# Attention weights transposed on TensorE, values laid out by DMA, one inverse root a unit, and PSUM operands on VectorE

**Trace summary.** One profiled execution on the slowest core, in us unless ns is written; L12 is line 12 of the kernel. 1 busy time (PEld: TensorE's weight loads), 2 busy tenths in 40 slices (PEclk: granted clock), 3 DMA queues, 4 the chain that ended last, 5 costly groups with the idle time before them and its releaser, 6 DMA issues.

```text
span 796.5 us, 14198 instructions; the slowest of 8 cores (790.0 to 796.5 us)
## 1 busy us (share of the span) xinstructions
PE 584.0 (73%) x4828; PEld 399.1 (50%) x4828; DVE 650.2 (82%) x1601; ACT 533.4 (67%) x1060; POOL 324.9 (41%) x258
## 2 busy tenths in 40 slices
PE   5756777778877967966868768867877786678656
PEld 3333545545654744643734635745665454446345
DVE  2489998998899899895346797999899989999962
ACT  1236876796778769664565568668767967877671
POOL 6156434634553464450001452464355346434600
PEclk9979999899789799897878888898888999999965
DMA  9201030030120120110210210210310401100000
GB/s 268 94 1 54 2 104 32 9 126 1 53 81 1 57 78 2 53 54 0 82 53 1 81 54 1 68 68 2 86 49 1 134 1 53 29 1 1 1 5 4
DMA packets 6120, 36.77 MB, mean 46 GB/s; under 512 B 672, under 2 KB 928, under 8 KB 2592
## 3 DMA queue, kind: packets, MB, share of 16 engines
q1 hardware_dynamic: 6048, 35.86, 14.2%
HBM read 35.73 MB, written 0.13 MB: 45 GB/s over the span
## 4 chain that ended last, share of the span: by engine, by line
DVE 43%; PE 33%; issue 17%; ACT 5%; DMA 1%; POOL 0%; DVEq 0%; SPq 0%; ACTq 0%; POOLq 0%
DVE rn_t L916 8%; PE sc L450 6%; DVE rn_g L913 5%; DVE rot L934 4%; PE mm L498 4%; DVE rstd L843 3%; DVE ssq L891 3%; PE mm L523 3%; PE mm L512 3%; DVE sums L964 3%; DVE rn L920 2%; PE pj L402 2%; DVE nvt L840 2%; PE pv L512 2%; PE sc L477 2%
## 5 line engine op out<-in xcount | busy, mean ns | idle before, releaser
L1187 POOL TENSOR_TENSOR cosp<-raw,tabs 128x512 f32<-128x512 f32 x96 | 138.6, 1452 | 308.3 <-ACT raw L650 308.3
L1203 POOL TENSOR_TENSOR rot<-rot,rn 128x512 f32<-128x512 f32 x96 | 99.5, 1046 | 70.6 <-DVE rn L920 37.7
L402 PE MATMUL pj<-attn_w,x_in 128*128 128x512 f32 x192 | 103.0, 662 | 23.4 <-issue 14.6
L1195 POOL TENSOR_TENSOR rot<-rot,cosp 128x512 f32<-128x512 f32 x48 | 74.1, 1543 | 48.9 <-DVE rot L934 48.9
L680 ACT ACTIVATE qT<-tp 128x512 f32<-128x512 f32 x52 | 31.1, 598 | 92.7 <-PE tp L425 92.7
L701 ACT ACTIVATE dense<-prT 32x256 f32<-32x256 f32 x208 | 85.7, 412 | 7.4 <-DVE prT L992 5.2
L916 DVE TENSOR_TENSOR rn_t<-rn_g,rn 128x16 f32<-128x16 f32 x144 | 82.6, 574 | 2.5
L425 PE MATMUL tp<-early_sb,rot 128*128 128x128 f32 x416 | 69.8, 298 | 18.4 <-POOL rot L1203 18.3
L412 PE MATMUL pj<-attn_w,x_in 128*128 128x512 f32 x96 | 55.1, 657 | 36.6 <-ACT sq L661 36.6
L498 PE MATMUL mm<-oT,attn_w 128*128 128x128 f32 x416 | 78.9, 367 | 3.7 <-ACT oT L722 3.7
L498 PEld LDWEIGHTS mm<-oT,attn_w 128*128 128x128 f32 x416 | 73.0, 272 | 8.0 <-ACT oT L722 5.9
(11 more groups left out here) (139 smaller groups left out, 1150.6 us busy)
## 6 DMA issues: line engine op xcount, KB each, us to landing
attn_w<-attn_w SPq DMA_DIRECT2D x26, 1024.0 KB, 4.9
ffn_w<-ffn_w SPq DMA_DIRECT2D x12, 533.0 KB, 4.2
late_sb<-late SPq DMA_DIRECT2D x1, 1547.5 KB, 9.3
early_sb<-early SPq DMA_DIRECT2D x1, 321.0 KB, 3.2
out<-out_sb SPq DMA_DIRECT2D x2, 64.0 KB, 1.7
```

Of the source, the lines that this page charges most:

```text
L402: pe.matmul(pj[j % 2][:, :], x, w_qk(layer)[:, j * 512:(j + 1) * 512], start=True, stop=True).then_inc(pj_filled, 1)
L1187: pool.tensor_tensor(by_head(cosp[:, cols]), by_head(raw[:, cols]), tab.unsqueeze(1).to_broadcast([128, HALF, DH]), ALU.mult).then_inc(cos ...
L1195: pool.tensor_tensor(rot[:, cols], rot[:, cols], cosp[:, cols], ALU.add).then_inc(added[j], 1)
L1203: pool.tensor_tensor(q, q, rn[:, j * HALF:(j + 1) * HALF].unsqueeze(2).to_broadcast([128, HALF, DH]), ALU.mult).then_inc(rot_done, 1)
```

**Old kernel.**

| | value |
|---|---|
| median of 3 runs | 797.83 us (797.51 to 798.71) |
| profiled execution, time | 798.33 us |
| its span on the slowest core | 796.5 us |
| VectorE (DVE) busy | 650.2 us, 82% |
| TensorE matmul (PE) busy | 584.0 us, 73% |
| ScalarE (ACT) busy | 533.4 us, 67% |
| GpSimd (POOL) busy | 324.9 us, 41% |
| mean granted TensorE clock, 8 cores | 0.881 to 0.898 |
| VectorE, all Q/K root operations (L901, L798 on `rn`, L913, L916, L920) | 199.1 us in 24 units |
| ScalarE, placing weights (L701, L711, L714) | 161.0 us in 26 units |
| DMA of 64 KB from `out_sb`, issue to landing | 1.7 us |

**Computes.**

```python
x = x + linear_attention(layernorm(x))
x = x + stack(layernorm(x))              # DEPTH = 6 layers of attention and feed-forward
x = x + window_attention(layernorm(x))   # one gated attention layer, no rotary turn
x = x + stack(layernorm(x))              # the same 6 layers and weights again

def stack(x):
    for i in range(DEPTH):
        q, k, v = split(shift_tokens(x) @ Wqkv[i])     # 16 heads of 64 each
        q, k = l2norm(q) * q_scale, l2norm(k) * k_scale
        q = q * cos * scale + rotate_half(q) * sin * scale
        k = k * cos / scale + rotate_half(k) * sin / scale
        # windows of 32 queries; the keys of a window are its own 32 and the 32 before
        attn = softmax(where(mask, -big, (q @ k.T) * 8.0))
        x = (attn @ v) @ Wo[i] + x
        a, gate = split(layernorm(shift_tokens(x)) @ W1[i] + b1[i])
        x = (a * gelu(gate)) @ W2[i] + b2[i] + x
    return x
```

**Modification.**

- Weights: `dve.transpose` of 32x32 blocks and ScalarE's `place_own` and `place_before` go. TensorE transposes four 128x128 blocks per half into the bank `sc[b]`, and ScalarE copies the bank to `prT` (`take_weights`).
- Values: `v` is one unit's buffer. 14 DMAs a unit, 64 KB each (two more of 64 KB when the tile is the first), lay `v` out as `v_ctx`, so that partitions 0 to 63 and 64 to 127 hold the 64 keys of each window. `values` makes 64 matmuls a unit of 64 rows by 64 columns against 32 columns, in place of 16 of 128x64 against 128 columns (and 16 small ones in the second tile).
- Root: one inverse root over 32 columns a unit, of 11 operations, in place of two over 16 columns with 11 operations each (12 counting both `rn_g` and `rn` of a step). Its sums and intermediate values lie in the PSUM bank `tp[0]`; `nvt` of the layer norm lies in `pv`.
- The sine product reads the projection bank `pj` in place of `raw`, and it is what frees the bank; the squares are taken from `raw`. The reciprocal of the weight sums is written to `sc[b]`, and the normalisation reads it there.
- The order of instructions on every engine is changed, and so is the order of DMAs on SyncE.

```diff
+        v = sb("v", [128, 2, INNER // 2])
+        v_ctx = sb("v_ctx", [128, TILES, WINS, INNER // 2])
+        prT = sb("prT", [128, HP, 128])
...
+        pv_var, nvt, pv_spread = pv[:, 0:1], pv[:, 1:2], pv[:, 128:256]
+        root_sum, root_g, root_t = (tp[0][:, i * 2 * H:(i + 1) * 2 * H] for i in range(3))
...
+            def spread_v(n, e):
+                t, src = n % TILES, v[:, e, :]
+                sp.wait_ge(v_drained, 2 * n + e + 1)
+                if e == 0:
+                    wait(sp, pv_filled, 2 * (n - 1))
+                own, before = slice(DH * e + WIN, DH * (e + 1)), slice(DH * e, DH * e + WIN)
+                for w in range(WINS):
+                    r = slice(w * WIN, (w + 1) * WIN)
+                    sp.dma_start(v_ctx[own, t, w, :], src[r]).then_inc(v_spread[n % 2], 16)
+                    if w + 1 < WINS:
+                        sp.dma_start(v_ctx[before, t, w + 1, :], src[r]).then_inc(v_spread[n % 2], 16)
...
+            def transpose_weights(m, b):          # TensorE
+                pe.wait_ge(p_normed[b], m + 1)
+                for i in range(4):
+                    c = (4 * b + i) * 128
+                    last = pe.transpose(sc[b][:, i * 128:(i + 1) * 128], pr[:, c:c + 128], ident)
+                last.then_inc(prT_filled, 1)
...
             def values(m, b):
+                pe.wait_ge(v_spread[m % 2], 16 * 2 * (2 * WINS - 1) * (m // 2 + 1))
+                if t:
+                    pe.wait_ge(v_crossed, 16 * 2 * (m // 2 + 1))
+                pe.wait_ge(prT_set, 2 * m + b + 1)
...
-                for h in heads:
-                    o, hv = at(h)
-                    last = pe.matmul(o, vl[:, t, hv], dense[:, h, :], start=(h - heads[0] < 2), stop=(t == 0),
-                                     skip_group_check=True)
...
+                for c in range(4 * b, 4 * b + 4):
+                    for w in range(WINS):
+                        for e in range(2):
+                            r, at = slice(DH * e, DH * (e + 1)), c % 4 * 128 + w * WIN
+                            last = pe.matmul(to[r, at:at + WIN], v_ctx[r, t, w, c * DH:(c + 1) * DH],
+                                             prT[r, c, w * WIN:(w + 1) * WIN], start=True, stop=True,
+                                             skip_group_check=True)
...
             for step in STEPS:                     # TensorE
+                scores(step - 2, 0)
                 ffn_hidden(step - 3, 1)
...
                 project_qk(step - 1, 1)
+                transpose_weights(step - 2, 0)
...
                 project_qk(step - 1, 3)
-                project_v(step - 1, 0)
+                transpose_weights(step - 2, 1)
                 values(step - 2, 0)
                 values(step - 2, 1)
+                scores_mask(step - 1, 0)
                 out_proj(step - 2, 0)
                 out_proj(step - 2, 1)
+                project_v(step - 1, 0)
+                mid_centre(step - 2)
+                scores_mask(step - 1, 1)
+                mid_var(step - 2)
                 transpose_qk(step - 1, 0)
...
-                act.activation(sq[:, j * 512:(j + 1) * 512], pj[j % 2][:, :], ACT.Square).then_inc(pj_drained, 1)
+                act.activation(sq[:, cols], raw[:, cols], ACT.Square).then_inc(squared, 1)
...
-            def place_own(m, b):
+            def take_weights(m, b):                # ScalarE
+                act.wait_ge(prT_filled, 2 * m + b + 1)
                 wait(act, pv_filled, 2 * (m - 1) + b + 1)
+                act.activation(prT[:, 4 * b:4 * b + 4, :], sc[b][:, :].rearrange("p (c t) -> p c t", c=4),
+                               ACT.Copy).then_inc(prT_set, 1)
...
+            def qk_root(n, i):                     # VectorE, i = 0, 1, 2
...
+                dve.tensor_tensor(root_g, root_sum, rn[:, :], ALU.mult).then_inc(rn_steps, 1)
+                dve.wait_ge(rn_steps, at + 1)
+                dve.tensor_tensor(root_t, root_g, rn[:, :], ALU.mult).then_inc(rn_steps, 1)
+                dve.wait_ge(rn_steps, at + 2)
+                dve.scalar_tensor_tensor(out=rn[:, :], in0=root_t, scalar=ROUND_LESS[i], in1=rn[:, :],
+                                         op0=ALU.subtract, op1=ALU.mult).then_inc(rn_steps, 1)
...
-                            for a in (raw, rot))
+                            for a in (pj[j % 2][:, :], rot[:, j * 512:(j + 1) * 512]))
...
+                dve.reciprocal(sc[b][:, 0:HALF], sums[:, hs]).then_inc(rs_done, 1)
...
             for step in STEPS:                     # VectorE
+                between_stacks(step - 3, 5)
+                sum_squares(step - 1, 1)
+                sum_squares(step - 1, 2)
+                sum_squares(step - 1, 3)
                 turn_sin(step - 1, 2)
+                qk_root_guess(step - 1)
+                qk_root(step - 1, 0)
+                qk_root(step - 1, 1)
                 between_stacks(step - 3, 6)
                 turn_add(step - 1, 1)
+                qk_root(step - 1, 2)
+                turn_sin(step - 1, 3)
+                add_attention(step - 2)
+                mid_root(step - 2, 0)
+                turn_add(step - 1, 3)
...
                 weight_sums(step - 1, 0)
                 invert_sums(step - 1, 0)
+                normalise(step - 1, 0)
+                turn_sin(step, 0)
+                weight_sums(step - 1, 1)
                 between_stacks(step - 2, 4)
+                turn_sin(step, 1)
+                invert_sums(step - 1, 1)
+                normalise(step - 1, 1)
                 sum_squares(step, 0)
```

More of the change, by code:

```diff
@@ L323, in _, with load_qk @@
         def _(sp):
-            def load_attn(layer):
-                use = 16 * (layer // 2)
+            def load_qk(layer):
                 wait(sp, pj_filled, PJ * TILES * (layer - 1) - 2)
@@ L329, in load_attn, with load_vo @@
                              ).then_inc(qk_in[layer % 2], 16)
+            def load_vo(layer):
                 wait(sp, wo_done, TILES * (layer - 1))
@@ L336, in load_ffn, with cross_v @@
                 sp.dma_start(ffn_w[k % 2][:, :], ffn_dram[k % LAYERS]).then_inc(ffn_in[k % 2], 16)
+            def spread_v(n, e):
[9 more added lines that the diff above has]
+                        sp.dma_start(v_ctx[before, t, w + 1, :], src[r]).then_inc(v_spread[n % 2], 16)
+            def cross_v(n):
+                wait(sp, pv_filled, 2 * n)
+                for e in range(2):
+                    sp.dma_start(v_ctx[DH * e:DH * e + WIN, 1, 0, :], v[128 - WIN:128, e, :]).then_inc(v_crossed, 16)
             sp.dma_start(early[:, :], early_dram).then_inc(early_in, 16)
             sp.dma_start(late[:, :], late_dram).then_inc(late_in, 16)
[L340 to L343, removed]
+            for layer in range(2):
+                load_qk(layer)
+                load_vo(layer)
+                load_ffn(layer)
+            sp.wait_ge(zeroed, 4)
+            for n in ALL_UNITS:
+                layer, t = n // TILES, n % TILES
+                spread_v(n, 0)
+                spread_v(n, 1)
+                if t == 0:
+                    cross_v(n)
+                    if 2 <= layer + 1 < A_LAYERS:
+                        load_vo(layer + 1)
+                        if layer + 1 != B_LAYER:
+                            load_ffn(layer + 1 if layer + 1 < B_LAYER else layer)
+                elif 2 <= layer + 2 < A_LAYERS:
+                    load_qk(layer + 2)
             for t in range(TILES):
@@ L391, in linear_attention, with qk_free @@
                 pe.matmul(mm[:, 0:T], a_wo, a_o[:, :], start=True, stop=True).then_inc(a_ydone, 1)
+            def qk_free(n, j):
+                if is_ffn(n):
+                    pe.wait_ge(qk_drained, 4 * ffn_unit(n) + j + 1)
+                else:
+                    pe.wait_ge(b_drained, 4 * (n - B_UNITS[0]) + j + 1)
             @for_units(ALL_UNITS)
@@ L398, in project_qk @@
                     pe.wait_ge(in_set, 2 * (n + 1))
-                wait(pe, pj_drained, PJ * n + j - 1)
+                if j < 2:
+                    wait(pe, v_drained, 2 * (n - 1) + j + 1)
+                else:
+                    qk_free(n, j - 2)
                 x = tile(x_in if is_ffn(n) else xb_in, t)
@@ L432, in scores_mask @@
                 wait(pe, sc_taken[b], n)
-                wait(pe, pv_drained, 2 * n if b else 0)
+                wait(pe, pv_drained if b else prT_set, 2 * n if b else 2 * n - 1)
                 pe.matmul(sc[b][:, :].rearrange("p (h c) -> p h c", c=CTX), identb[:, :],
@@ L465, in values @@
                         pe.wait_ge(in_set, 2 * (m + 2))
[L466 to L473, removed]
-                for h in heads:
-                    o, hv = at(h)
-                    last = pe.matmul(o, vl[:, t, hv], dense[:, h, :], start=(h - heads[0] < 2), stop=(t == 0),
-                                     skip_group_check=True)
[L479 to L483, removed]
+                to = (pv, sc[1])[b]
+                for c in range(4 * b, 4 * b + 4):
+                    for w in range(WINS):
```

(49 more changed lines are left out.)

122 lines of the change are left out of this document (29 added, 93 removed).

**Effect.** Faster: a run takes 11.5% less time than it did.

The changed kernel takes 708.5 us (median of 4 runs, 700.52 to 713.24), against 797.67 us before: ratio 0.8847, 95% interval 0.8766 to 0.8929, or 89 us less. Its profiled execution took 700.52 us with a span of 698.7 us. This kernel scatters more (700 to 713 us) than the one before (797.2 to 798.7). The ratio leaves out the run of 713.24 us, which counts as slow, being over 1.5% above the fastest.

What follows compares the result with a forecast made beforehand. The prediction took VectorE to bound the kernel, with TensorE next once about 7 us a unit left VectorE. It took 2.9 us off each of 26 steps, 75 us in all: 798 - 75 = 723 us, range 695 to 768 us.

Steps and rivals of the forecast that it cites:

- VectorE bounds the first 17.9 us of a step: From `x_in` to `x_mid`, the chain was said to lie almost wholly on VectorE, in a step of 27.56 us.
- The root shrinks from 8.3 to about 3 us: VectorE's root operations per unit: one root of 11 operations at 0.25 to 0.28 us each, so 5.3 us go.
- ScalarE loses 6.2 us of placing and gains 1.2: On ScalarE, 6.2 us of placing the weights goes and about 1.2 us of copies comes.
- Each half of the value matmuls takes about 2.6 us: On TensorE, value matmuls become 128 instructions, priced from sixteen small ones in 0.65 us; 5 us of values before `x_mid`.
- The last 9.6 us stay: Layer norm and feed-forward part after `x_mid`, a chain between TensorE and VectorE, was said to be hardly shortened.
- 2.9 us off each of 26 steps: Whole step: `x_mid` about 14.5 us after `x_in` against 17.9, step 24.2 us at best; 75 us in all.
- The value copies will overlap: The seven DMAs of the second half were expected to overlap, as they do not depend on each other.
- The strongest way to the other side: Value copies one behind the other at 1.7 us each: values start 12.6 us after `x_in`, about 873 us; slower overall, 0.10.

**Why the prediction was right in its direction and size, and where it erred.**

A unit's input `x_in` starts a step, `x_mid` is the same after the attention part, and a step ends with the next `x_in`. The granted clock is that of TensorE, 1.00 its upper and 0.50 its lower level.

The main cause of the 89 us is that VectorE's work between `x_in` and `x_mid` became short enough to leave the chain (17.5 us of busy time in a step's first stretch before, 11.7 us after), and `x_mid` came 13.0 us after `x_in` in place of 18.0. Most of VectorE's share is the single inverse root, 5.7 us a unit of the 7.1 that VectorE lost. With the old two roots put back into the changed kernel it took 802.8 us, 94 us more and a little slower than before the change. But the single root put alone into the old kernel gave only 6 us (791.7 us), and with seven or eight of ScalarE's placing copies a unit left out too it gave 6 us as well (791.9 us). So the root is needed for the gain and does not carry it alone. That the placing, which before ended almost as late, had to go too is argued from these runs; it wasn't put back into the changed kernel.

- **"VectorE bounds the first 17.9 us of a step."** True, but it wasn't alone, and this step of the argument was too simple. With the single root alone, `x_mid` came 17.8 us after `x_in` in the step looked at, now waiting for the output projection behind ScalarE's placing, and 16.3 us in the next; they lasted 27.8 and 26.7 us against 27.6 before, and the others alternate in much the same way. With seven or eight placing copies a unit left out and the old root kept, it came 18.0 us after, now behind the root, and the kernel took 817.4 us. Two paths ended together.
- **"The root shrinks from 8.3 to about 3 us."** Right in size: the operations sum to 2.1 us a unit and span 3.0 us, with an addition of 0.68 us among them. The reason given, a PSUM input for each small operation, was not what counted. With the root's values in SBUF the kernel took 709.5 us against 708.5; only one operation, the guess, was held up much (1129 ns against 191), and the later ones ran when GpSimd's addition was over. In the kernel before, too, the commonest of the root's operations, all from SBUF, took 161 ns where GpSimd was idle and 965 ns where it was busy.
- **"ScalarE loses 6.2 us of placing and gains 1.2."** Right: 127.9 us over 26 units is 4.9 us a unit.
- **"Each half of the value matmuls takes about 2.6 us."** This term was mis-sized: 64 of them took 2.06 us and the next 64 took 1.87 us, 1.3 us less a step than the 5.2. They began 6.9 us after `x_in`, as forecast. It is most of why `x_mid` came 13.0 us after `x_in` where 14.5 was forecast, since TensorE is the engine that `x_mid` waits for now; VectorE was ready 0.8 us earlier. The output projection, 3.78 us at a granted clock of 0.50 in the old kernel, took 1.95 us at 1.00, and the forecast has no word on the clock.
- **"The last 9.6 us stay."** Right: 9.8 us. It isn't guaranteed, though. With the old roots put back it grew to 11.0 to 12.5 us, at a clock of 0.84 down to 0.73. With the single root and fewer placing copies in the old kernel, `x_mid` came 2.4 us earlier, but this stretch grew to 11.2 to 13.5 us (GpSimd's four multiplications, 4.94 us, behind `x_mid`, and TensorE for 7 us at a clock of 0.54), and the kernel took 791.9 us.
- **"2.9 us off each of 26 steps."** This term was mis-sized most: an undisturbed step lost 4.8 us (27.6 to 22.8), which over 26 steps would be 125 us. But three steps of the slowest core lasted 25.9 to 27.3 us, in one of them with the clock at 0.62 after a wait for the value copies; the last step of all kept its length (28.8 to 28.6 us); and the four steps around the gated layer lost only 11 us together (127.5 to 116.4 us). The sum came to 89 us. That it lies near 75 is in part luck: a term too small by 1.9 us a step met losses that the forecast left out.
- **"The value copies will overlap."** Only in landing. Their issues run one behind another on SyncE at 0.63 us each, the last lands 6.9 us after `x_in`, and the value matmuls wait for it. With three of the seven copies of the second half left out the kernel took 679.0 us, so they cost up to 29 us: 0.6 us in an undisturbed step, and more where one issue took 1.2 to 2.1 us. The strongest way to the other side was the right place to look, with a price of 0.63 us a copy in place of 1.7.

Why the root and the placing together were still not enough in the old kernel is shown in part. With both shortened, and TensorE's new order and filler matmuls added, it took 784.8 us. Its `x_mid` came 15.4 us after `x_in`, against 13.0 in the changed kernel: the single root started 12.9 us after `x_in`, against 8.6. The rows put the difference on the weights' block transposes left on VectorE (1.4 us), on sine products lengthened by collisions with GpSimd (1.4 us) and on an addition ahead of the root (1.4 us). One of these was tested in the changed kernel: with the sine product reading SBUF again it took 716.5 us, 1.0 us a step more. Behind `x_mid`, half of the steps of the old kernel with all of these parts had the clock at 0.97 or more and took 10.8 to 11.1 us, the others took 12.5 to 13.3 us at 0.86 or less. So even its steps with the clock nearly full behind `x_mid` took 26.3 to 26.6 us against 22.8. In them the clock was 0.78 to 0.89 ahead of `x_mid`, where VectorE set the time; the clock alone does not make the gain. TensorE's order around the layer norm, undone alone, gave 703.2 us, no loss. The transposes, the place of the addition and ScalarE's full placing weren't tried by themselves in the changed kernel.

**What to carry to other kernels.**

Before pricing an engine's relief, look for the path that ends just behind it: here two ended within a microsecond. Shortening either alone was worth 6 us or less, both together 6 us, and with the rest of the change 89 us. Time taken from an engine off the chain can make a kernel slower, when it opens a gap in TensorE's work and the low clock seen behind that gap lands on the chain. Look at more than one step: here neighbouring steps of one kernel differed by up to 2.4 us. Count many small DMAs by their issue time on one queue (0.63 us each here), not only by their landing.

**What the runs showed of the hardware.**

- Two VectorE operations of unchanged size rose from 768 and 700 ns to 1189 and 1274 ns when only the root was shortened, because more of them then ran beside GpSimd's products and additions; with one input in PSUM the sine product stayed at 684 ns, though GpSimd was busy beside all 96 of them. The Trainium skill, "SBUF — State Buffer", section "Who interferes with whom", says that a VectorE instruction with two SBUF inputs contends with a GpSimd instruction that reads SBUF, and one with at most one SBUF input does not, outside the 2-port modes. The 1087 ns from SBUF against 684 ns from PSUM, in kernels that differ in nothing else, agree with it. The guess of the root has one input, and it too was held up when that lay in SBUF (1129 ns against 191); whether it ran in such a mode no run shows.
- An issue of a 64 KB copy within SBUF held SyncE for 0.59 us. It isn't a matter of the copy alone: the issue of a 1 MB weight load took 0.33 us before and 0.58 us in the changed kernel, as these lines of the two timelines show, and why is not shown.

```profile
157.41 0.33 SPq L331 DMA_DIRECT2D attn_w<-attn_w  x1
...
160.36 0.58 SPq L329 DMA_DIRECT2D attn_w<-attn_w  x1
```

- The Trainium skill, "DMA: Bandwidth & Descriptors", section "Issuing engines are not separate DMA queues", calls the issue time usually small beside the DMA itself. For one copy that is so here (0.59 of 2.0 us); but seven issues in a row took 4.3 us, and the last copy landed 2.0 us after its issue began, so for the seven together the issue was the larger part.
- Taking 2.9 us a unit off ScalarE made the old kernel 2.5% slower (817.4 us): TensorE's granted clock from `x_mid` to the next `x_in` was 0.77 and 0.70 in turn, against 0.93 in the step looked at of the kernel before.
